# Norm between two attentions in two halves, and 682 feed-forward units in six even tiles

**Profiler page.** How to read it: one execution, slowest core, us unless ns; L and a number is a source line. 1 busy time by engine, 2 the same in 40 slices (tenths; PEclk the granted TensorE clock), 3 DMA queues, 4 the chain that set the end, 5 groups by cost and what they waited for, 6 DMA issues and landing times.

```text
span 2654.0 us, 39461 instructions
## 1 busy us (share of the span) xinstructions
PE 2302.0 (87%) x13038; PEld 1424.2 (54%) x13038; DVE 1559.4 (59%) x4440; ACT 987.1 (37%) x3452; POOL 756.5 (29%) x622
## 2 busy tenths in 40 slices
PE   4888899798997989879898898988899788997988
PEld 3446564465644646446564565545565465644655
DVE  3556565565555565565664666557665565655655
ACT  0442325434253242532434433443324424254241
POOL 1232223323233232231422423223322322232232
PEclk8899899898998989989899898999999998998989
DMA  5100111001100002001020011100101001110011
GB/s 169 59 14 19 56 38 36 25 9 56 47 27 24 30 35 73 1 24 40 25 73 1 25 40 40 57 1 31 58 17 57 25 9 56 38 36 25 16 49 56
DMA packets 54686, 100.70 MB, mean 38 GB/s; under 512 B 11486, under 2 KB 45232, under 8 KB 52152
## 3 DMA queue, kind: packets, MB, share of 16 engines
q1 hardware_dynamic: 54456, 97.84, 10.9%
HBM read 90.79 MB, written 7.04 MB: 37 GB/s over the span
## 4 chain that ended last, share of the span: by engine, by line
PE 37%; issue 32%; DVE 18%; POOL 8%; ACT 3%; SPq 1%; POOLq 0%; DVEq 0%; DMA 0%; ACTq 0%
PE bank L1359 7%; PE bank L1290 4%; DVE scratch L897 4%; PE bank L1260 4%; PE bank L1377 4%; PE bank L1194 3%; POOL diag L431 3%; PE bank L1303 2%; DVE scratch L863 2%; PE bank L1248 2%; DVE scratch L861 2%; POOL scratch L431 2%; PE bank L1274 2%; POOL rnorm L421 2%; PE bank L1253 2%
## 5 line engine op out<-in xcount | busy, mean ns | idle before, releaser
L431 POOL TENSOR_TENSOR diag<-square,neg_max 128x512 bf16<-128x512 f32 x192 | 195.9, 1042 | 575.7 <-DVE neg_max L887 429.8
L421 POOL TENSOR_TENSOR rnorm<-ssq,half_power 128x8 f32<-128x8 f32 x128 | 236.9, 1864 | 389.0 <-ACT scratch L580 388.6
L780 DVE CUSTOM_DVE_ANT_0 scratch<-bank,near 128x512 f32<-128x512 f32 (+3 forms) x512 | 227.0, 486 | 140.2 <-issue 140.2
L556 ACT ACTIVATE scratch<-bank,key_bias 128x256 f32<-128x256 f32 (+3 forms) x512 | 240.3, 524 | 166.5 <-PE bank L1105 159.9
L897 DVE RECIPROCAL scratch<-bank 128x512 f32<-128x512 f32 (+1 forms) x80 | 217.3, 2716 | 139.2 <-PE bank L1290 139.2
L598 ACT ACTIVATE scratch<-bank 128x512 f32<-128x512 f32 (+1 forms) x256 | 125.3, 541 | 455.4 <-PE bank L1260 455.4
L580 ACT ACTIVATE scratch<-bank 128x64 f32<-128x64 f32 x1024 | 211.7, 264 | 136.9 <-PE bank L1194 81.8
L1194 PE MATMUL bank<-wqkv,hT 128*128 128x512 f32 x512 | 241.1, 632 | 15.1 <-ACT hT L566 15.1
L1359 PE MATMUL bank<-stack,w_high 128*128 128x512 f32 (+1 forms) x768 | 227.4, 412 | 0.0
L580 ACT ACTIVATION_READ_ACCUMULATOR scratch<-bank 128x1 f32 x1024 | 209.1, 249 | 0.0
L1377 PE MATMUL bank<-w,scratch 128*128 128x256 f32 (+1 forms) x768 | 190.4, 394 | 0.0
(11 more groups left out here) (187 smaller groups left out, 4368.6 us busy)
## 6 DMA issues: line engine op xcount, KB each, us to landing
wqkv<-in_L_ffn_wqkv_dram SPq DMA_DIRECT2D x17, 1536.0 KB, 6.5
w<-w_scratch SPq DMA_DIRECT2D x16, 1364.0 KB, 6.0
w<-in_L_ffn_w_dram SPq DMA_DIRECT2D x17, 640.0 KB
wo<-in_L_ffn_wo_dram SPq DMA_DIRECT2D x17, 512.0 KB, 4.0
y<-in_L_attn_x_dram SPq DMA_DIRECT2D x9, 512.0 KB, 4.8
mod_row<-mod_scratch SPq DMA_DIRECT2D x8, 512.0 KB, 4.3
x_res<-in_L_attn_x_dram SPq DMA_DIRECT2D x8, 512.0 KB, 4.0
out_dram<-x_res SPq DMA_DIRECT2D x8, 512.0 KB, 3.3
```

The costliest lines, as they stand in the source:

```text
L421: return e.tensor_tensor(dst, src, half_power[:, 0:width], ALU.pow)
L431: return e.tensor_tensor(dst.rearrange("p (t c) -> p t c", t=NT), square[:, 0:1, :].to_broadcast([P, NT, P]), values.rearrange("p (t o) -> ...
L556: e.activation(probs1[:, kt % 2, 2 * pair + a, 0:w], bank[((2, 3), (4, 7))[unit % 2][a]][:, 0:w], ACT.Exp, scale=SLOPE[h], bias=key_bias[: ...
L780: e.tensor_tensor_reduce(masked1[:, 2 * (it % 2) + a, 0:w], bank[score_bank(g, pair, it) + a][:, 0:w], near[:, NEAR[it]:NEAR[it + 1]], -1. ...
```

**Starting point.**

| what | value |
|---|---|
| time, median of 3 runs | 2646.22 us (2636.69 to 2650.64) |
| profiled execution: its own time, and its span | 2655.88 us, 2654.0 us |
| TensorE busy | 2302.0 us (87%) |
| VectorE busy | 1559.4 us (59%) |
| ScalarE busy | 987.1 us (37%) |
| GpSimd busy | 756.5 us (29%) |
| mean granted TensorE clock | 0.93 |
| TensorE waiting for the normalised stream, total over 8 batches | 39.5 us |

**Computes.**

```python
h = layernorm(x) * (1 + ca) + sa
x = x + ga * causal_attention_16_heads(h)          # ALiBi bias
h = layernorm(x) * (1 + cb) + sb                   # the norm between the two attentions
y = h
for l in range(2):                                 # two layers
    s = shift_token(y)                             # second 128 features come from the token before
    q, k, v = split(s @ wqkv[l])                   # 8 heads of 64
    q, k = rotary(l2norm(q) * qs), rotary(l2norm(k) * ks)
    y = y + local_attention(q, k, v) @ wo[l]       # window of 128
    h = layernorm(shift_token(y)) * lg + lb
    a, g = split(h @ w1[l] + b1[l])                # 682 units each
    y = y + (a * gelu(g)) @ w2[l] + b2[l]
out = x + gb * y
```

**Patch.** The sum, the statistics, the root and the scaling between the two attentions are done for tokens 0 to 255 and then for tokens 256 to 511. In both layers TensorE turns the first 256 tokens, projects token tile 0 to q and k, turns the other 256, and goes on. ScalarE makes all the copies into `hT`, two for each half, ahead of its squares; VectorE no longer copies. GpSimd takes two roots of two columns in place of one of four. The 682 units are cut into six tiles of `HB = 114` (the last has 112), in the bias, the loads of `w2`, and both products.

```diff
+    HB = (HID + HT - 1) // HT
-    HREST = HID - (HT - 1) * P
+    HREST = HID - (HT - 1) * HB
...
 # GpSimd
-                e.wait_ge(s_var, at(i, s_var, 1))
-                power(rstd[:, :], small[:, 0, :], NT).then_inc(s_rstd, 1)
+                for n in range(2):
+                    e.wait_ge(s_var, at(i, s_var, n + 1))
+                    power(rstd[:, 2 * n:2 * n + 2], small[:, 0, 2 * n:2 * n + 2], 2).then_inc(s_rstd, 1)
 
                 e.wait_ge(s_v, at(i, s_v, 2))
                 fill(hT[:, 1:2, 0:1], zero_one[:, 0:1]).then_inc(s_zero, 1)
...
 # ScalarE
-                    e.wait_ge(s_xT, at(i, s_xT, l + 1))
-                    e.activation(hT[:, 0, :], bank[0][:, :], ACT.Copy).then_inc(s_sT, 1)
+                    for n in range(2):
+                        e.wait_ge(s_xT, at(i, s_xT, 2 * l + n + 1))
+                        half, to = slice(n * T // 2, (n + 1) * T // 2), slice(n * T // 2 + 1, min((n + 1) * T // 2 + 1, T))
+                        e.activation(hT[:, 0, half], bank[0][:, half], ACT.Copy).then_inc(s_sT, 1)
+                        e.activation(hT[:, 1, to], bank[1][:, to.start - 1:to.stop - 1], ACT.Copy).then_inc(s_sT, 1)
...
 # VectorE
-                e.wait_ge(s_x1, at(i, s_x1, 2))
-                whole_stats(x_res)
-                for t in range(NT):
-                    e.scalar_tensor_tensor(x_ffn[:, t, :], x_res[:, t, :], mv[:, 1 + t, 0:1], mod_row[:, 2, :],
-                                           ALU.subtract, ALU.mult).then_inc(s_vec, own_step())
-                e.wait_ge(s_vec, at(i, s_vec, tally[0]))
-                e.wait_ge(s_rstd, at(i, s_rstd, 1))
-                for t in range(NT):
-                    e.scalar_tensor_tensor(x_ffn[:, t, :], x_ffn[:, t, :], rstd[:, t:t + 1], mod_row[:, 1, :],
-                                           ALU.mult, ALU.add).then_inc(s_xf, 1)
+                    e.wait_ge(s_x1, at(i, s_x1, n + 1))
+                    for t in (2 * n, 2 * n + 1):
+                        e.bn_stats(stats[:, t, 0, :], x_res[:, t, :]).then_inc(s_vec, own_step())
+                    e.wait_ge(s_vec, at(i, s_vec, tally[0]))
+                    e.memset(wait_word[:, 0:1], 0.0)
+                    for t in (2 * n, 2 * n + 1):
+                        e.bn_aggr(mv[:, 1 + t, :], stats[:, t, 0, :]).then_inc(s_vec, own_step())
+                    e.wait_ge(s_vec, at(i, s_vec, tally[0]))
+                    e.tensor_scalar(small[:, 0, 2 * n:2 * n + 2], mv[:, 1 + 2 * n:3 + 2 * n, 1], EPS, None, ALU.add).then_inc(s_var, 1)
+                    for t in (2 * n, 2 * n + 1):
+                        e.scalar_tensor_tensor(x_ffn[:, t, :], x_res[:, t, :], mv[:, 1 + t, 0:1], mod_row[:, 2, :],
+                                               ALU.subtract, ALU.mult).then_inc(s_vec, own_step())
+                    e.wait_ge(s_vec, at(i, s_vec, tally[0]))
+                    e.wait_ge(s_rstd, at(i, s_rstd, n + 1))
+                    for t in (2 * n, 2 * n + 1):
+                        e.scalar_tensor_tensor(x_ffn[:, t, :], x_ffn[:, t, :], rstd[:, t:t + 1], mod_row[:, 1, :],
+                                               ALU.mult, ALU.add).then_inc(s_xf, 1)
 
                 for l in range(DEPTH):
-
-                    e.wait_ge(s_xT, at(i, s_xT, l + 1))
-                    e.tensor_copy(hT[:, 1, 1:T], bank[1][:, 0:T - 1]).then_inc(s_sTd, 1)
...
 # TensorE
+                    turn_stream(0)
+                    if l == 0:
+                        e.wait_ge(s_x1, at(i, s_x1, 2))
                     e.wait_ge(s_zero, at(i, s_zero, 1))
                     e.wait_ge(s_lw[0], at(i, s_lw[0], 16 * (l + 1)))
                     for t in range(NT):
+                        if t == 1:
+                            turn_stream(1)
+                        if t in (0, 2):
+                            e.wait_ge(s_sT, at(i, s_sT, (2 * l + t // 2 + 1) * KD))
                         for n in range(2):
                             for k in range(KD):
                                 ins = e.matmul(bank[QK_BANK[t][n]][:, :], hT[:, k, t * P:(t + 1) * P],
...
-                                    ins = e.matmul(b[0:r, :], w[:, k, half * HID + m * P:half * HID + m * P + r],
+                                    ins = e.matmul(b[0:r, :], w[:, k, half * HID + m * HB:half * HID + m * HB + r],
                                                    (plain_x, shifted_x)[k][:, part_x, :],
                                                    start=(n == 0 and k == 0), stop=(n == 2 and k == KD - 1))
```

More of the change, by code:

```diff
@@ L196, in adaln_block @@
         s_modr = sem("mod_rows_loaded", 16)
-        s_var = sem("variance_ready", 4, before=1)
-        s_rstd = sem("rstd_ready", 4, before=1)
+        s_var = sem("variance_ready", 5, before=1)
+        s_rstd = sem("rstd_ready", 5, before=1)
         s_yn = sem("first_norm_ready", NT, before=NT)
@@ L225, in adaln_block @@
         s_xf = sem("ffn_input_ready", NT)
-        s_xT = sem("stream_transposed", DEPTH)
+        s_xT = sem("stream_transposed", DEPTH * 2)
         s_zero = sem("first_column_zeroed", 1)
-        s_sT = sem("first_features_ready", DEPTH)
-        s_sTd = sem("shifted_features_ready", DEPTH)
+        s_sT = sem("layer_features_ready", DEPTH * 2 * KD)
         s_qk2 = sem("qk2_ready", DEPTH * 2 * NT)
@@ L310, in load_layer @@
             if what == 3:
-                e.dma_start(w2[:, 0:HT - 1, :], w2_in[l, 0:(HT - 1) * P, :].rearrange("(k p) n -> p k n", p=P)).then_inc(s_lw[3], 16)
-                e.dma_start(w2[0:HREST, HT - 1, :], w2_in[l, (HT - 1) * P:HID, :]).then_inc(s_lw[3], 16)
+                e.dma_start(w2[0:HB, 0:HT - 1, :], w2_in[l, 0:(HT - 1) * HB, :].rearrange("(k p) n -> p k n", p=HB)).then_inc(s_lw[3], 16)
+                e.dma_start(w2[0:HREST, HT - 1, :], w2_in[l, (HT - 1) * HB:HID, :]).then_inc(s_lw[3], 16)
         @block.sync
@@ L335, in _ @@
                 for half in range(2):
-                    c(b1[:, l, half, 0:HT - 1],
-                      b1_in[l, half * HID:half * HID + (HT - 1) * P].rearrange("(m p) -> p m", p=P), thin=True)
+                    c(b1[0:HB, l, half, 0:HT - 1],
+                      b1_in[l, half * HID:half * HID + (HT - 1) * HB].rearrange("(m p) -> p m", p=HB), thin=True)
                     c(b1[0:HREST, l, half, HT - 1:HT],
-                      b1_in[l, half * HID + (HT - 1) * P:(half + 1) * HID].rearrange("(p m) -> p m", m=1), thin=True)
+                      b1_in[l, half * HID + (HT - 1) * HB:(half + 1) * HID].rearrange("(p m) -> p m", m=1), thin=True)
             for l, w in enumerate((w1, w1_other)):
@@ L398, in _ @@
         def _(e):
-            e.memset(w2[:, HT - 1, :], 0.0)
             e.memset(half_power[:, :], -0.5).then_inc(s_cst_dve, 1)
@@ L485, in _ @@
                     fill(shifted_x[:, :, 0:1], zero_one[:, 0:1]).then_inc(s_zx, 1)
-                    e.wait_ge(s_var, at(i, s_var, 2 + l))
+                    e.wait_ge(s_var, at(i, s_var, 3 + l))
                     power(rstd[:, :], small[:, 5, :], NT).then_inc(s_rstd, 1)
-                    e.wait_ge(s_rstd, at(i, s_rstd, 2 + l))
+                    e.wait_ge(s_rstd, at(i, s_rstd, 3 + l))
                     diagonal(rstd_diag, rstd[:, :]).then_inc(s_rd, 1)
@@ L494, in _ @@
                                         b2[:, l:l + 1, :].to_broadcast([P, 2, D]), ALU.add).then_inc(s_bias, 1)
-                e.wait_ge(s_var, at(i, s_var, 4))
+                e.wait_ge(s_var, at(i, s_var, 5))
                 power(rstd[:, :], small[:, 0, :], NT).then_inc(s_rstd, 1)
@@ L618, in _ @@
                     for m in range(HT):
-                        r = P if m < HT - 1 else HREST
+                        r = HB if m < HT - 1 else HREST
                         e.wait_ge(s_gr, at(i, s_gr, l * HT + m + 1))
@@ L731, in _ @@
             e.wait_ge(s_b1p, 1)
-            for rows, ms in ((P, slice(0, HT - 1)), (HREST, slice(HT - 1, HT))):
+            for rows, ms in ((HB, slice(0, HT - 1)), (HREST, slice(HT - 1, HT))):
                 e.tensor_tensor(b1[0:rows, :, :, ms], b1[0:rows, :, :, ms],
@@ L974, in _ @@
                         if l == DEPTH - 1 and m == HT - 2:
-                            e.wait_ge(s_rstd, at(i, s_rstd, 4))
+                            e.wait_ge(s_rstd, at(i, s_rstd, 5))
                             for t in range(NT):
@@ L1005, in _ @@
                     for m in range(HT):
-                        r = P if m < HT - 1 else HREST
+                        r = HB if m < HT - 1 else HREST
                         c = (l * 2 + half) * HT + m
                         for k in range(KD):
-                            ins = e.matmul(bank[4][0:r, c:c + 1], w[:, k, half * HID + m * P:half * HID + m * P + r],
+                            ins = e.matmul(bank[4][0:r, c:c + 1], w[:, k, half * HID + m * HB:half * HID + m * HB + r],
                                            lnb[:, l, k:k + 1], start=(k == 0), stop=(k == KD - 1))
@@ L1178, in _, with turn_stream @@
                 for l in range(DEPTH):
```

(12 more changed lines are left out.)

**Predicted.** Bound by a chain through four engines around the norm: 8 x (1.2 - 0.2), about 8 us gained, or 26 with a quarter's chance of full clock; about 11 us likeliest, giving 2635 us, range 2617 to 2646.

**After the run.** The edit saved 0.62% of the run time.

The changed kernel takes 2630.71 us (median of 4 runs, 2628.4 to 2633.3); the kernel before, run beside it, 2648.04 us (2636.69 to 2650.64). The ratio is 0.9938, with a 95% interval of 0.9908 to 0.9967. The forecast was 2635 us. The two profiled executions lie further apart than these medians: 2628.4 us for the changed kernel, 2655.88 us for the kernel before.

The account below looks back on a forecast made before the run.

Parts of the forecast that it names:

- one gain, of the norm's halves: Between and after the two attentions' norm: 1.2 us gained per batch less 0.2 in layer 1, times 8, about 8 us.
- Its weighting: Whole kernel: about 8 us gained at the slow clock, 26 at full clock with a quarter's chance; likeliest about 11 us.
- the path that was forecast: First layer, first attention to first square: the square moves from 178.13 to about 176.9, a gain of 1.2 us per batch.
- a chain, and not a busy engine: Around the norm between the attentions: a chain through four engines sets the time; the gain is what the first square moves.
- the fill of the zero column: GpSimd, after both roots: 0.40 us of work puts the projection's start at about 169.8 instead of 172.14, not at 167.9.
- the slow clock: TensorE, first projection: clock 0.50 again after a gap of nearly 3 us; gain 1.2 us per batch, 3.4 at full clock.
- the first token tile's projection: First layer, first batch: starts at about 169.8 and ends at about 175.4 at the slow clock, 173.3 at full clock.
- that turning and its copies: First layer, second half, ahead of ScalarE's squares: from the first tile's end at about 175.4 to the first square at about 176.9.
- The second layer's turning and copying: Second layer: turning saves about 1 us before the projection, but squares wait for copies: 290.4 instead of 290.23, 0.2 us lost.
- the even tiles are worth nothing: Feed-forward tiles: no gain, since four matmuls take 1.08 us with 128 units and 1.09 with 42.

**Why the prediction was right, and where it was wrong.**

The forecast was 2635 us within 2617 to 2646. The time, 2630.71 us, lies inside that range, and the way was right. That it came so near the forecast was in good part luck. The sum held one gain, of the norm's halves. It had nothing for the even tiles, whose gain of 18.6 us and loss of 13.6 nearly cancel, and nothing for layer 1 behind its first square, where the traces show another gain. Its weighting was off too: three quarters of 8 us and one quarter of 26 make 12.5 us, not 11. Between the two profiled executions, 27.4 us apart where the medians differ by 17.3, the first square of layer 0 came nearer to the end of the first attention by 14.5 us over eight batches, the second feed-forward products took 18.6 us less, the turn of the loop took 13.6 us more, and layer 1 from its first square to its second product took 11.8 us less, with a higher clock. The other stages took 4 us more in sum.

- **The main cause of the outcome is the norm in halves, and the path that was forecast is less than half of its gain in the trace.** With the halves alone the kernel took 2630.39 us, 0.9926 of the kernel before; the whole change took 0.9938. The even tiles alone took 2638.3 us, 0.995, but beside the halves they brought nothing that can be measured, since their gain of 18.6 us met their loss of 13.6. On the path that was forecast, from the first attention to the first square of layer 0, the kernel with the halves alone gained 9.5 us over eight batches, where the forecast had 1.2 us in each, or 9.6 (8.5 to 14.5 us in the three kernels that are the same there). Another 16.5 us of its 25.6 in the trace lie in layer 1 behind the first square, where TensorE's mean granted clock was 0.927 instead of 0.907. The forecast had nothing there, and why the clock is higher stays open.
- **That a chain, and not a busy engine, sets the time around the norm was right.** When, in the changed kernel, GpSimd's fill of the zero column was moved ahead of its roots, the first squares of layer 0 came 24.8 us earlier in sum over eight batches, and the span was 24.3 us shorter.
- **That the fill of the zero column, which GpSimd does behind the second root, would hold the projection was right.** In the first batch the forecast put the first projection 9.2 us behind the start of the output projection instead of 11.55; it was 9.18. TensorE waited 2.6 to 2.8 us for the fill. With the fill moved ahead of the roots the kernel took 2600.2 us, so this one place costs more than the whole change gained.
- **That the slow clock would come again was right.** The granted clock was 0.50 in the projection's first matmuls, as before. In the first batch the first square moved by 1.84 us instead of the forecast 1.2: the first token tile's projection took 5.34 us until the second half's turning (5.6 forecast), and that turning and its copies 1.18 (1.5 forecast). What the low clock costs is shown by the moved fill: it shortened the gap by 2.1 us, and the way from turning to first square by 3.7 us, since the clock then stayed at 1.00.
- **The second layer's turning and copying were small, as forecast, but with the other sign.** A loss of 0.2 us per batch was forecast; from the end of layer 0's second product to layer 1's first square it took 6.13 us on average before, 6.05 with the halves alone and 5.90 with the whole change.
- **The step that failed: "the even tiles are worth nothing".** It rested on the first product, where the units are the columns of the weights and 128, 114 or 42 of them cost the same (1.08 to 1.09 us for four matmuls, before and after). In the second product the units are the rows that are summed, and there the changes between 128 and 42 rows stopped the weight load for 0.33 us each: 11.90 us for each product instead of 10.75. With the last tile summed over 128 rows, padded with zeros, it took 10.73 us and the kernel 2631.5 us, without even tiles. So it is the change between 128 and 42 rows that costs; changes between 114 and 112 rows show no such stop. The Trainium skill, on the page "TensorEngine Tiling (Array Packing)", under "Key Properties", says that TensorE is drained when the tiling mode changes. The stops of 0.33 us would agree with that if 42 rows are another mode than 128, which no run here shows.
- **The loss at the turn of the loop was not looked for.** The forecast had taken the load of `w2` as unchanged. Over 114 partitions it ran at a share of 0.40 of the 16 DMA engines (126 GB/s) where it had run at 0.99 (347 GB/s), and VectorE's first work of the next batch waited 3.5 to 3.9 us instead of 1.4 to 1.5. With the same bytes loaded over 112 and 2 partitions the share was 1.04, the wait 1.4 to 1.6 us, and the kernel took 2622.3 us. The Trainium skill, on the page "DMA: Bandwidth & Descriptors", under "Why a DMA increments its semaphore by 16 and not by 1", says that a transfer runs on the largest number of engines up to 16 that divides the slowest dimension of both of its sides; for 114 that is 6, an estimate of 0.375 of the 16 by that page, and the measured 0.40 agrees.

The trace suggests that VectorE waits for its next instructions at the turn of the loop. The named releaser had ended long before, while in all 49 turns of the seven executions VectorE started 1.9 to 2.1 us after a packet on a queue that carries instructions; under the slow load that packet came about 2 us later, just behind the load's end. That the packet belongs to VectorE, and why it comes later under the slow load, no run separates. Open remains why the stages behind the first squares run at different clocks: stages with the same instructions differ by 1.5 to 3 us from batch to batch, so that gains of a few us do not add up.

**What to carry to other kernels.**

Cut a summed dimension into pieces of nearly equal rows, or pad the last with zeros, and look at the weight loads for stops where the rows change. Then check what the new size does to the transfers that fill it: here 114 partitions in place of 128 slowed a load to about a third and delayed an engine that does not use what it loads. Where a chain is cut in halves, ask of each small operation in it (here one fill of a column) which half it now stands behind: 2 us of waiting there cost nearly 4, because TensorE's clock fell in the gap. And where a forecast time comes out, add up the stages all the same: here a gain and a loss that nobody had looked for stood behind it.

**What was not expected of the hardware.**

- A change between 128 and 42 summed rows stops TensorE's weight load for 0.33 us. Without the changes a product of 48 matmuls takes 1.15 us less (six such stops are gone). Changes between 114 and 112 rows show no stop.
- The same 1 KB rows load at 347 GB/s over 128 partitions and at 126 GB/s over 114; cut into 112 and 2 they load at 343 GB/s.
- A load by DMA that VectorE does not use delays VectorE's start into the next turn of the loop by about 2 us: the last packet on an instruction queue comes that much later, and VectorE starts 1.9 to 2.1 us behind it in either case.
- With a gap of 0.75 us behind the turning TensorE's clock stayed at 1.00 in seven of eight batches; with 2.6 to 2.8 us it was at 0.50 in the projection's first matmuls. The gap alone does not decide: in its first batch the kernel before had 0.93 us there and 0.50 too, after TensorE had stood idle for 4.94 us ahead of the turning (1.54 us in the second batch with the moved fill).
